# Turning and splitting the projection weights inside the projection stage of a cross-attention and feed-forward kernel

### What does this kernel compute?

```python
q = heads(layernorm(x) @ Wq.T); k = heads(context @ Wk.T); v = heads(context @ Wv.T)
scores = where(mask, q @ k.T / sqrt(32), -inf)
x = x + merge(softmax(scores) @ v) @ Wo.T
n = layernorm(x); prev = n shifted by one row of its sequence (zero in front)
xr = mu_r*n + (1-mu_r)*prev; xk = mu_k*n + (1-mu_k)*prev
out = x + sigmoid(xr @ W_r.T) * (square(relu(xk @ W_k.T)) @ W_v.T)
```

### Which lines change?

The block for the first three weights goes, and its loads, transposes and splits move into the projection block, as do the mask's load and store and the making of the identity. The two PSUM banks for turning serve the weights too. The first two blocks of rows are taken out of the loop, which now starts at the second sequence. Their products are as before. Of the diff, with the two short helpers on ScalarE and VectorE that go with it:

```diff
-            prepare_weights(nc, "qkv", [wq, wk, wv], nat, loaded, w, ident, identity_made, 0, mask, mask_rows.ap())
-            project(nc, x, context, w[0], w[1], w[2], ident, ...)
+        project(nc, x, context, [wq, wk, wv], mask, ident, identity_made, ..., mask_rows.ap())
...
+        BETWEEN = {1: (1, range(2)), 2: (1, range(2, C)), C: (2, range(2)), C + 1: (2, range(2, C))}
...
         def _(sp):
-            for j in range(NB):
-                load_x(0, j)
-                load_c(0, j)
+            load_x(0, 0)
+            load_w(0)
+            load_c(0, 0)
+            load_w(1)
+            load_w(2)
+            sp.dma_start(mask_in[:], ...)
+            load_x(0, 1)
+            load_c(0, 1)
+            sp.wait_ge(mask_made, 1)
+            for g in range(G):
+                sp.dma_start(mask_rows..., mask_row...)
...
         def _(pe):
+            def turn_w(k, banks):
+                if 0 in banks:
+                    pe.wait_ge(w_loaded[k], 16)
+                for c in banks:
+                    pe.wait_ge(t_free, weight_turns(k) + c + 1)
+                    for o in range(C):
+                        last = nc.tensor.transpose(t_bank[c % 2][:, o * P:(o + 1) * P],
+                                                   nat[k][:, o, c * P:(c + 1) * P], ident[:])
+                    last.then_inc(w_turned, 1)
...
-            def stage(i, j, ahead):
+            def stage(i, j, ahead, begin=False):
...
                         if first + o == 0:
                             turn_c(i, j, range(2, C))
+                        if begin and first + o in BETWEEN:
+                            turn_w(*BETWEEN[first + o])
+                if begin:
+                    pe.wait_ge(t_free, weight_turns(2) + C + 2)
...
+            pe.wait_ge(identity_made, 2)
+            turn_w(0, range(C))
             turn_x(0, 0, range(C))
-            with pe.Fori(0, B - 1) as i:
+            stage(0, 0, (0, 1), begin=True)
+            stage(0, 1, (1, 0))
+            with pe.Fori(1, B - 1) as i:
...
         def _(act):
+            def weight_high(k, banks):
+                for c in banks:
+                    act.wait_ge(w_turned, k * C + c + 1)
+                    nc.scalar.activation(w[k][0][:, c, :], t_bank[c % 2][:], ACT.Copy).then_inc(turned_high, 1)
...
         def _(dve):
+            def weight_low(k, banks):
+                for c in banks:
+                    dve.wait_ge(turned_high, weight_turns(k) + c + 1)
+                    nc.vector.tensor_tensor(w[k][1][:, c, :], t_bank[c % 2][:], w[k][0][:, c, :].bitcast(F32),
+                                            ALU.subtract).then_inc(t_free, 1)
...
             moments_of(0, 0)
             normalise(0, 0)
+            weight_low(0, range(C))
             split_low(0, 0, 0, xT)
+            dve.wait_ge(mask_loaded, 16)
+            nc.vector.tensor_scalar(mask_row[:], mask_in[:], MASKED, -MASKED, ALU.mult, ALU.add).then_inc(mask_made, 1)
```

More of the change, by code:

```diff
@@ L57, in load_weights, with prepare_weights @@
         sp.dma_start(nat[k][:], w.rearrange("(o p) c -> p o c", p=P)).then_inc(loaded[k], 16)
-def prepare_weights(nc, tag, weights, nat, loaded, halves, ident, identity_made, started, mask=None, mask_rows=None):
+def prepare_weights(nc, tag, weights, nat, loaded, halves, ident, identity_made, started):
     with ExitStack() as ctx:
@@ L68, in prepare_weights @@
         low_made = ctx.enter_context(nc.semaphore(f"{tag}_low"))
[L69 to L74, removed]
         block = ctx.enter_context(nc.Block())
@@ L79, in _ @@
             load_weights(sp, weights[started:], nat[started:], loaded[started:])
[L80 to L91, removed]
         @block.tensor
@@ L122, in _, with project @@
                                             halves[k][0][:, c, :].bitcast(F32), ALU.subtract).then_inc(low_made, 1)
[L123 to L129, removed]
+def project(nc, x, ctx_in, weights, mask, ident, identity_made, q_half, k_half, v_rows, mask_rows):
     with ExitStack() as ctx:
@@ L137, in sem @@
             return ctx.enter_context(nc.semaphore("a_" + name))
+        nat = [sb(f"nat{k}", [P, C, D]) for k in range(3)]
+        w = [[sb(f"w{k}_{s}", [P, C, D], F32R) for s in range(2)] for k in range(3)]
+        mask_in = sb("mask_in", [B, L], U8)
+        mask_row = sb("mask_row", [B, L], F32R)
         x_in = [sb(f"x_in{j}", [P, TT, D]) for j in range(NB)]
@@ L154, in project @@
         c_loaded = [sem(f"c_loaded{j}") for j in range(NB)]
+        w_loaded = [sem(f"w_loaded{k}") for k in range(3)]
+        w_turned = sem("w_turned")
+        mask_loaded = sem("mask_loaded")
+        mask_made = sem("mask_made")
+        mask_stored = sem("mask_stored")
         PB = 3 * C
+        BETWEEN = {1: (1, range(2)), 2: (1, range(2, C)), C: (2, range(2)), C + 1: (2, range(2, C))}
         power_made = sem("power_made")
@@ L173, in project, with turns, weight_turns @@
         block = ctx.enter_context(nc.Block())
+        def turns(i, j, before):
+            weights_before = C if isinstance(i, int) and i == 0 and j == 0 else 3 * C
+            return (NB * i + j) * 2 * C + (weights_before + before)
+        def weight_turns(k):
+            return 0 if k == 0 else 2 * C + k * C
         @block.sync
@@ L198, in store, with load_w @@
                                  ).then_inc(v_stored, 16)
-            for j in range(NB):
-                load_x(0, j)
-                load_c(0, j)
+            def load_w(k):
+                sp.dma_start(nat[k][:], weights[k].rearrange("(o p) c -> p o c", p=P)).then_inc(w_loaded[k], 16)
+            load_x(0, 0)
[3 more added lines that the diff above has]
+            load_w(2)
+            sp.dma_start(mask_in[:], mask.rearrange("b x y k -> (b x y) k")).then_inc(mask_loaded, 16)
+            load_x(0, 1)
+            load_c(0, 1)
+            sp.wait_ge(mask_made, 1)
+            for g in range(G):
+                sp.dma_start(mask_rows.rearrange("(b g) k -> g b k", g=G)[g], mask_row[:].bitcast(F32)
+                             ).then_inc(mask_stored, 16)
             with sp.Fori(0, B - 1) as i:
@@ L214, in _ @@
             sp.wait_ge(v_stored, 16 * G * (NB * B + 1))
+            sp.wait_ge(mask_stored, 16 * G)
         @block.tensor
         def _(pe):
+            def turn_w(k, banks):
[7 more added lines that the diff above has]
+                    last.then_inc(w_turned, 1)
             def turn(src, i, j, before, turned, banks):
                 for c in banks:
-                    pe.wait_ge(t_free, (NB * i + j) * 2 * C + (before + c + 1))
+                    pe.wait_ge(t_free, turns(i, j, before) + (c + 1))
                     for tt in range(TT):
@@ L235, in turn_c @@
                 turn(c_in[j], i, j, C, c_turned, banks)
-            def stage(i, j, ahead):
+            def stage(i, j, ahead, begin=False):
                 n = NB * i + j
                 turn_c(i, j, range(2))
-                for first, w, src in ((0, wq, xT), (C, wk, cT)):
-                    pe.wait_ge(t_free, n * 2 * C + (2 + C + first))
+                for k, first, src in ((0, 0, xT), (1, C, cT)):
+                    pe.wait_ge(t_free, weight_turns(1) + C + 2 if begin and k == 1 else turns(i, j, first) + (2 + C))
                     for o in range(C):
                         pe.wait_ge(bank_free, n * PB + (first + o + 1))
-                        products(nc, p_bank[(first + o) % 6][:], lambda s, c: w[s][:, c, o * P:(o + 1) * P],
+                        products(nc, p_bank[(first + o) % 6][:], lambda s, c: w[k][s][:, c, o * P:(o + 1) * P],
                                  lambda s, c: src[s][:, c, :]).then_inc(projected, 1)
@@ L253, in stage @@
                     products(nc, p_bank[(2 * C + tt) % 6][:], lambda s, c: cT[s][:, c, tt * P:(tt + 1) * P],
-                             lambda s, c: wv[s][:, c, :]).then_inc(projected, 1)
+                             lambda s, c: w[2][s][:, c, :]).then_inc(projected, 1)
                     if ahead and tt == 0:
                         turn_x(*ahead, range(2, C))
+            pe.wait_ge(identity_made, 2)
+            turn_w(0, range(C))
             turn_x(0, 0, range(C))
-            with pe.Fori(0, B - 1) as i:
+            stage(0, 0, (0, 1), begin=True)
+            stage(0, 1, (1, 0))
+            with pe.Fori(1, B - 1) as i:
                 stage(i, 0, (i, 1))
@@ L266, in _ @@
         def _(pool):
+            make_identity(nc, ident, identity_made)
             nc.gpsimd.memset(power[:], -0.5).then_inc(power_made, 1)
@@ L292, in stage @@
                                              ).then_inc(out_high, 1)
+                        if begin and first + o in BETWEEN:
+                            weight_high(*BETWEEN[first + o])
                 if ahead:
                     split_high(*ahead, xT[0], x_turned)
+            weight_high(0, range(C))
             split_high(0, 0, xT[0], x_turned)
-            with act.Fori(0, B - 1) as i:
+            stage(0, 0, (0, 1), begin=True)
```

(24 more changed lines are left out.)

### What does the profiler show before the change?

The page is one execution under the profiler, slowest core; times in us unless marked ns, Lnnn a source line. Parts: engine busy times, 40 slices in busy tenths (PEclk is TensorE's granted clock), DMA queues, the critical chain, the costliest instruction groups (busy, mean ns, idle before and its releaser), DMA issues. The chain is left out here.

```text
span 3185.0 us, 46801 instructions
## 1 busy us (share of the span) xinstructions
PE 3055.9 (96%) x16048; PEld 2006.3 (63%) x16048; DVE 2160.8 (68%) x3793; ACT 1553.2 (49%) x2891; POOL 1780.6 (56%) x1355
## 2 busy tenths in 40 slices
PE   6999999789999999999999999999966999999998
PEld 5888888645555555555555555555524888888887
DVE  4554445277777777777777777777724777777775
ACT  2222222136666666666666666666642433443342
POOL 0000000049999999999999999999952222222120
PEclk8999999979999999999999999999987999999999
DMA  4655555353232323232323232333112133223221
GB/s 177 209 204 202 209 186 197 138 129 95 68 95 68 95 68 95 69 95 69 98 74 96 74 93 77 86 83 81 48 58 81 61 99 105 77 81 105 92 66 53
DMA packets 209966, 331.14 MB, mean 104 GB/s; under 512 B 40064, under 2 KB 74952, under 8 KB 209800
## 3 DMA queue, kind: packets, MB, share of 16 engines
q1 hardware_dynamic: 209800, 329.06, 34.5%
HBM read 209.20 MB, written 118.10 MB: 103 GB/s over the span
## 5 line engine op out<-in xcount | busy, mean ns | idle before, releaser
L682 DVE TENSOR_REDUCE b_part_max<-b_m 128x1 f32<-128x512 f32 x2048 | 1260.0, 679 | 408.4 <-PE b_m L597 408.3
L639 POOL TENSOR_TENSOR b_acc<-b_acc,b_prob 128x512 f32<-128x512 f32 x1024 | 1274.6, 1300 | 0.0
L668 ACT ACTIVATE b_prob<-b_score 128x512 f32<-128x512 f32 x2048 | 1039.2, 623 | 300.3 <-PE b_score L558 182.8
L558 PE MATMUL b_score<-b_q_stack,b_k_stack 99*128 99x512 f32 x2048 | 843.4, 417 | 14.2 <-DMA b_q_stack<-b_max_half 13.1
L597 PE MATMUL b_m<-b_k_stack,b_q_stack 97*128 97x512 f32 x2048 | 816.9, 408 | 23.4 <-DMA b_k_stack<-mask_rows 22.9
L558 PEld LDWEIGHTS b_score<-b_q_stack,b_k_stack 99*128 99x128 f32 x2048 | 385.6, 189 | 368.4 <-issue 211.8
L570 PE MATMUL b_out<-b_prob,b_v_in 128*32 128x512 f32 x4096 | 493.9, 600 | 1.0 <-ACT b_prob L668 1.0
L597 PEld LDWEIGHTS b_m<-b_k_stack,b_q_stack 97*128 97x128 f32 x2048 | 392.9, 192 | 117.8 <-DVE b_part_max L682 47.3
L639 POOL TENSOR_TENSOR b_acc<-b_prob 128x512 f32<-128x512 f32 x256 | 320.6, 1285 | 134.7 <-ACT b_prob L668 134.7
L271 POOL TENSOR_TENSOR a_rstd<-a_variance,a_power 128x4 f32<-128x4 f32 x16 | 16.2, 1011 | 520.9 <-DVE a_variance L321 520.9
L570 PEld LDWEIGHTS b_out<-b_prob,b_v_in 128*32 128x32 f32 x4096 | 107.0, 109 | 238.2 <-issue 175.1
(11 more groups left out here) (85 smaller groups left out, 2805.2 us busy)
## 6 DMA issues: line engine op xcount, KB each, us to landing
b_q_stack<-q_half SPq DMA_DIRECT2D x192, 256.0 KB, 4.5
b_k_stack<-k_half SPq DMA_DIRECT2D x384, 128.0 KB
q_half<-a_q_out SPq DMA_DIRECT2D x32, 1024.0 KB, 5.8
k_half<-a_k_out SPq DMA_DIRECT2D x32, 1024.0 KB, 5.4
a_x_in<-in_x_dram SPq DMA_DIRECT2D x16, 1024.0 KB, 7.6
a_c_in<-in_ctx_dram SPq DMA_DIRECT2D x16, 1024.0 KB, 5.5
v_rows<-a_v_out SPq DMA_DIRECT2D x64, 256.0 KB, 2.9
b_v_in<-v_rows SPq DMA_DIRECT2D x32, 512.0 KB, 6.9
```

What stands on the lines that cost most here:

```text
L558: nc.tensor.matmul(score[place(n, u) % RING][:], k_stack[p][:, h, kc * P:(kc + 1) * P], q_stack[p][:, n % 2, h, :], start=True, stop=True) ...
L639: nc.gpsimd.tensor_tensor(total[:, h, :], prob[0][:, h, :] if kc == 1 else total[:, h, :], prob[kc][:, h, :], ALU.add).then_inc(pool_added, 1)
L668: nc.scalar.activation(prob[kc][:, h, :], score[place(n, u) % RING][:], ACT.Exp).then_inc(read_out, 1)
L682: nc.vector.tensor_reduce(part_max[t % 2][:, col, j:j + 1], bank[:], mybir.AxisListType.X, ALU.max).then_inc(m_free, 1)
```

### What were the times without the change?

| | |
|---|---|
| time, median of 3 runs | 3184.07 us (3182.38 to 3185.74) |
| the profiled execution: its own time / its span | 3186.76 / 3185.0 us |
| mean granted TensorE clock | 0.977 |
| PE, DVE, ACT, POOL busy | 96%, 68%, 49%, 56% |
| loads of Wq, Wk, Wv issued at | 0.75, 1.26, 1.81 us |
| stores of the mask rows issued from | 17.43 us |
| first load of x issued at | 21.55 us |
| granted clock in 20 to 40 us, 40 to 50, 50 to 60 | 0.50, 0.87, 1.00 |
| PE busy in 40 to 250 us | 210.0 of 210 us |

### What was predicted before the run?

What counts is when TensorE's first product starts and what is put between products afterwards. 17.1 us earlier less 4.7 given back is 12.4; with half a microsecond for clock, 3184.1 - 12.9 = 3171.2 us, range 3166.5 to 3175.0.

### Faster or slower?

New time over old: 0.996, so close to no change.

| | before | after |
|---|---|---|
| time, median (lowest to highest), 6 runs each | 3184.90 us (3182.38 to 3186.68) | 3172.28 us (3170.94 to 3173.04) |
| ratio, 95% interval | | 0.996 [0.9947, 0.9972] |
| the profiled execution: its own time / its span | 3186.76 / 3185.0 us | 3170.94 / 3169.2 us |
| mean granted TensorE clock | 0.977 | 0.980 |
| PE, DVE, ACT, POOL busy | 96, 68, 49, 56% | 96, 68, 49, 56% |

The changed kernel is 12.6 us faster, 0.4%; 12.9 us were forecast. The engines' shares over the whole span do not change, so the reading is done at the start, up to the second block of rows.

What follows compares the result with a forecast made beforehand.

Steps and rivals of the forecast that it cites:

- x in at about 6.5 us, moments and normalising 6.3 us, Wq's second pair from 13.6 us: Kernel start: x, loaded first, arrives where Wq did; normalising ends near 12.8 us, VectorE's low halves delay Wq's second pair 0.8 us.
- A pair of banks costs 2.5 us, first product 17.1 us earlier: Turning ahead of the first product: pairs through two PSUM banks at 2.5 us each; first product at 22.8 instead of 39.9.
- 4.7 us given back: Among the first products: 32 transposes at 1.03 us for 8 cost 4.1 us, waiting for VectorE's late q banks 0.6.
- Half a microsecond more: Transposes ahead of the first product: at full clock up to 2 us more gained, of which half a microsecond was counted.
- The way to a slower result: First block's 144 products: stops between them hold the clock lower, 34 us more, about 3205 us; chance of slower 0.02.

### Why was the prediction right?

The main cause: before, the first load of x was issued only at 21.55 us, behind the weights' whole block and its mask stores, and the first product had to wait for load, moments, normalising and turning, to 39.90 us. Now x is the first transfer, VectorE prepares it from 6.06 us on while weights arrive, and the first product starts at 21.77 us (22.38 in a second profile). Some 4 us are paid back among the products; the time falls from 3184.9 to 3172.3 us.

- **The forecast: x in at about 6.5 us, moments and normalising 6.3 us, Wq's second pair from 13.6 us.** Measured: 6.06, 6.25 and 12.97 us. That x's place in the queue carries most of the gain was shown by putting it behind the three weights: 3181.3 us, which leaves 3.2 us of the gain. Of the 9.0 us lost there some 2.6, by an estimate from the rows, is not the arrival but VectorE's fixed order, in which Wq's low halves wait for x.
- **A pair of banks costs 2.5 us, first product 17.1 us earlier.** Measured: pairs of 2.5 to 2.6 us, first product 18.1 and 17.2 us earlier in two pairs of profiles. With all three weights turned in front, four more such pairs stood there, and the kernel took 3176.7 us, 4.4 more. With early loads alone and the weights' block kept, it took 3179.3 us: the early load is worth 5.2 us. There x had landed at 14.50 us and lay untouched until the block's end at 21.71; the rest of the gain came only where the work on x runs while the weights arrive.
- **4.7 us given back: 4.1 for the 32 transposes of keys' and values' weights, which now stand between products, and 0.6 of waiting for VectorE.** Measured: 4.1 us by the distances between products, of which 0.52 us is the one wait seen, and 4.4 us by the medians when the turns were left out. The transposes themselves cost a little less than counted, as the distance from bank to bank grows by only 0.8 to 0.9 us per turn, less than the 1.03 us that its eight instructions show: matmul durations overlap. So this term was over-sized, by 0.3 to 0.6 us.
- **Half a microsecond more if the transposes ahead of the first product run at full clock.** Those up to 20 us did not: 1.85 to 1.97 us for 8, against 1.03 later. In one of two profiles the clock rose at 19.70 us, the context's pair ahead of the first product took 1.30 us instead of 1.94, and the first product came 0.6 us earlier than in the other profile, where it rose at 23.88. What the forecast did not count is that the rise can also fall into the first products: the first 12, start to the next turn, took 4.11 and 2.83 us in two profiles of the kernel before, 2.84 and 3.56 in two of the changed one. Together with the first product's own shift that moved the gain at the second block of rows by 2.9 us, more than this term.
- **The way to a slower result, TensorE at half rate through the first block (3205 us).** It did not come: in all eight profiles the turns of the context behind the first 12 products already took 1.03 or 1.04 us for 8.

The mechanism was right, and so were the terms one by one, within about a microsecond. That their sum, 12.9 us, meets 12.6 to 0.3 us is in part luck: terms off by half a microsecond and more offset one another, and the gain at the second block of rows was 15.3 us in one pair of profiles and 12.4 in the other, by when the clock rose, and that spread is ten times the miss.

### What carries over to other kernels?

At the start of a program, find the operand with the longest chain behind its arrival, and load it first: here x, whose moments and normalising take 6.25 us before TensorE can turn it. Prepare in front only what the first product needs, and put the preparation of the rest between products that already run: here turning a pair of banks cost 2.5 to 2.6 us ahead of the first product, where the clock was at its lower level and the engines wait for one another, and 1.0 us between products. A block's boundary can hide a load that has long landed: the early load alone brought 5.2 of 12.6 us.

### What did the runs show of the hardware?

The granted clock has to be read from its first record on. Two stretches by windows (us, then busy time and count of PE, PEld, DVE, ACT and POOL, then PEclk, the DMA share and GB/s), the kernel before and then the kernel after:
```profile
30.00:40.00 10.00, 5.65 (x25) 4.58 (x25) 4.79 (x9) 2.96 (x5) 1.02 (x1) 0.50 0.43 159
```
```profile
10.00:20.00 10.00, 6.54 (x28) 4.86 (x26) 6.01 (x11) 4.15 (x8) 0.37 (x1) 1.00 1.05 387
```
The first shows 0.50 (1.2 GHz), the second 1.00 (2.4 GHz); yet 8 transposes took 1.97 us in the first and 1.94 to 1.97 in the second, and 1.03 later in both. The 1.00 of the second is no record: the first clock record in that trace is full clock from 19.70 us on, and the view shows 1.00 where there is none yet. In all eight traces the durations change where the first record stands. In the kernel before it is full clock from 11.92 us on, and the transposes of the weights' block start 0.213 us apart up to there and 0.109 us behind it; in the kernel after, 0.213 us before 19.70 and 0.109 behind. That the lower level held before the first record is inferred from these distances. The Trainium skill (TensorE: Matmul & The Clock Gate, "Seeing it yourself") says that clock events in a trace have been observed to be unreliable; in these eight traces the recorded rises at the start agree with the durations. The mean granted clock of 0.977 and 0.980 counts the unrecorded start as full clock.

In the kernel before, the clock had risen in the weights' block at 11.92 us; TensorE was idle from 15.13 us, the record falls to 0.50 at 18.75, and it rises again only at 42.64 us, 2.7 us behind the start of the first product.

In the same work, TensorE reached its full rate before the first product in one execution and within the first 12 in others: by the records at 19.70 us in the changed kernel's first profile, 23.88 in its second, and 25.91 in the kernel without keys' and values' turns, whose work is the same up to there; the first 12 products took 2.84, 3.56 and 4.50 us to the next turn. The same page of the Trainium skill ("Part 1: The HAM clock gate") says that the point of the change varies from run to run; the three numbers agree.
